# Conditioned transformer block on one core: reordered opening, later loads of w1 and w2, and the feed-forward bias computed in the last half batch

**Profile.** The page is one execution under the profiler, slowest core; times in us unless marked ns, Lnnn a source line. Parts: engine busy times, 40 slices in busy tenths (PEclk is TensorE's granted clock), DMA queues, the critical chain, the costliest instruction groups (busy, mean ns, idle before and its releaser), DMA issues.

```text
span 728.2 us, 13984 instructions
## 1 busy us (share of the span) xinstructions
PE 699.7 (96%) x4304; PEld 429.2 (59%) x4304; DVE 486.2 (67%) x937; ACT 445.5 (61%) x830; POOL 273.3 (38%) x234
## 2 busy tenths in 40 slices
PE   7999999999999999999999999999999999999997
PEld 7865434445444444444444544534378999999996
DVE  4167697887888888879788788788233545445410
ACT  3202677767777776867776777777954454445542
POOL 3563207306215223420630620310054566646653
PEclk8675799999999999999999999999999999999999
DMA  8322331222112211222122212220000000000001
GB/s 308 100 59 70 128 78 47 52 66 58 46 48 59 69 45 44 62 66 49 44 59 65 53 44 56 63 60 2 3 1 1 30 30 7 22 29 29 29 1 58
DMA packets 25143, 38.93 MB, mean 53 GB/s; under 512 B 6646, under 2 KB 10012, under 8 KB 25116
## 3 DMA queue, kind: packets, MB, share of 16 engines
q1 hardware_dynamic: 22876, 32.82, 17.4%
q10 hardware_dynamic: 2240, 5.77, 2.0%
HBM read 8.67 MB, written 4.19 MB: 18 GB/s over the span
## 4 chain that ended last, share of the span: by engine, by line
PE 77%; DVE 12%; issue 5%; ACT 1%; SPq 1%; POOL 1%; DMA 1%; DVEq 1%; ACTq 0%
PE work L848 14%; PE scores L848 12%; PE pv L916 12%; PE shifted L952 12%; PE scores L934 8%; DVE neg_max L754 7%; PE shifted L1129 6%; PE pv L1129 3%; PE scores L1129 3%; PE work L905 1%; PE work L867 1%; ACT probs L497 1%; SPq L310 1%; DVE at_lo L636 1%; PE pv L1004 1%
## 5 line engine op out<-in xcount | busy, mean ns | idle before, releaser
L754 DVE TENSOR_REDUCE neg_max<-scores 128x1 f32<-128x512 f32 x512 | 330.5, 683 | 89.3 <-PE scores L934 88.6
L497 ACT ACTIVATE probs<-shifted 128x512 f32<-128x512 f32 x504 | 276.7, 601 | 78.3 <-PE shifted L952 75.9
L934 PE MATMUL scores<-k_stack,q_stack 48*128 48x512 f32 x512 | 199.7, 473 | 12.8 <-DVE neg_max L754 9.5
L952 PE MATMUL shifted<-q_stack,k_stack 50*128 50x512 f32 x504 | 195.7, 459 | 0.1
L952 PEld LDWEIGHTS shifted<-q_stack,k_stack 50*128 50x128 f32 x504 | 81.2, 186 | 126.4 <-ACT probs L497 106.0
L916 PE MATMUL pv<-probs,v_ones 128*32 128x512 f32 x1024 | 137.3, 608 | 0.8 <-ACT probs L497 0.7
L433 POOL TENSOR_TENSOR q_stack<-probs,q_stack 128x512 fp32r<-128x512 f32 x64 | 82.8, 1299 | 99.7 <-ACT probs L573 94.7
L934 PEld LDWEIGHTS scores<-k_stack,q_stack 48*128 48x128 f32 x512 | 81.1, 191 | 33.3 <-DVE neg_max L754 25.6
L570 ACT ACTIVATE q_stack<-scores,b_now 128x512 fp32r<-128x512 f32 x64 | 44.1, 690 | 87.0 <-PE scores L848 87.0
L342 POOL TENSOR_TENSOR rstd<-mean_var,eps 128x4 f32<-128x4 f32 x16 | 3.2, 201 | 169.1 <-DVE mean_var L600 169.1
L356 POOL TENSOR_TENSOR q_hi<-q_lo,zero 128x512 fp32r<-128x512 f32 x16 | 16.6, 1039 | 95.9 <-ACT q_lo L460 95.9
(11 more groups left out here) (171 smaller groups left out, 1182.3 us busy)
## 6 DMA issues: line engine op xcount, KB each, us to landing
q_stack<-q_hi SPq DMA_DIRECT2D x128, 64.0 KB, 2.3
k_stack<-k_hi SPq DMA_DIRECT2D x128, 64.0 KB, 2.2
q_stack<-q_lo SPq DMA_DIRECT2D x64, 64.0 KB, 2.3
k_stack<-k_lo SPq DMA_DIRECT2D x64, 64.0 KB, 2.3
out_dram<-resid ACTq DMA_DIRECT2D x8, 512.0 KB, 2.7
probs<-in_L_cond_w_dram SPq DMA_DIRECT2D x2, 1024.0 KB, 9.5
resid<-in_x_dram SPq DMA_DIRECT2D x1, 2048.0 KB, 7.8
resid<-in_x_dram SPq DMA_DIRECT2D x1, 1536.0 KB, 14.8
```

The source lines that it names most:

```text
L497: act.activation(probs[:, kt % 2, h, :], bank[:, :], ACT.Exp, scale=float(HD) ** -0.5).then_inc(exp_ok, 1)
L754: dve.tensor_reduce(neg_max[:, g % 2, col:col + 1], score_bank(g, t)[:, :], AX.X, ALU.max, negate=True).then_inc(max_ok, 1)
L934: pe.matmul(score_bank(g, t)[:, :], q_stack[rows, g, pair, P * qt:P * qt + P], k_stack[rows, g, pair, :], start=True, stop=True).then_inc( ...
L952: pe.matmul(shifted_bank(i, slot, t)[:, :], k_stack[rows, slot, pair, P * kt:P * kt + P], q_stack[rows, slot, pair, :], start=True, stop=T ...
```

**Starting point.**

- median of 3: 735.02 us (732.6 to 735.52)
- profiled execution: 730.31 us, span 728.2 us
- busy, TensorE (PE): 699.7 us, 96% of the span
- busy, VectorE (DVE): 486.2 us, 67%
- busy, ScalarE (ACT): 445.5 us, 61%
- busy, GpSimd (POOL): 273.3 us, 38%
- mean granted clock of TensorE, as a share of full speed: 0.962

**Reference program.**

```python
def block(x, t_emb, ...):
    residual = x
    xn = layernorm(x, ln1_w, ln1_b)
    shift_a, scale_a = jnp.split(t_emb @ wt_attn + bt_attn, 2, axis=-1)
    xn = xn * (1.0 + scale_a[:, None, :]) + shift_a[:, None, :]
    q = (xn @ wq + bq).reshape(B, S, H, hd).transpose(0, 2, 1, 3)   # k and v likewise
    scores = jnp.einsum('bhqd,bhkd->bhqk', q, k) / math.sqrt(hd)
    attn = jax.nn.softmax(scores, axis=-1)
    out = jnp.einsum('bhqk,bhkd->bhqd', attn, v).transpose(0, 2, 1, 3).reshape(B, S, D)
    x = residual + (out @ wo + bo)
    residual = x
    xn = layernorm(x, ln2_w, ln2_b)
    shift_f, scale_f = jnp.split(t_emb @ wt_ffn + bt_ffn, 2, axis=-1)
    xn = xn * (1.0 + scale_f[:, None, :]) + shift_f[:, None, :]
    h = jax.nn.gelu(xn @ w1 + b1, approximate=False)
    return residual + (h @ w2 + b2)
```

**Patch.** SP loads the condition and three vectors first; x of batch 0 goes to ScalarE's queue, ahead of the modulation weights, wq and wk. The low parts of wq, wk, wv and wo are made on GpSimd. The bias of q and k is computed with the shift as weights and wq, wk as moving side (rows of 8 by 256, turned back by four transposes). All four q and k projections of batch 0 come before the first score tile, and the four pieces of the v projection come into unit 0. For unit 0 ScalarE writes the high parts directly, VectorE makes the low parts, and the twelve stack loads are shared between SP's and ScalarE's queue. w1 and w2 are loaded behind those on SP's queue. The statistics and normalisation of batch 1 move ahead of unit 0. The eight pieces of the hidden bias between the score tiles of unit 0 go, as does a run of 16 dummy matmuls; instead the last half batch has two products of 512 columns, two copies and eight small transposes.

```diff
+        def values_at(i):
+
+            return ((0, 0), (0, 8)) if isinstance(i, int) and i == 0 else ((1, 0), (1, 4))
...
-            sp.dma_start(resid[:, 0, :, :], x_v[:, 0, :].rearrange("p (t d) -> p t d", t=T)).then_inc(x_in[0], 16)
             sp.dma_start(cond_rows, cond).then_inc(cond_in, 16)
-            for name, v, n in vectors:
-                sp.dma_start(attn[at[name]:at[name] + n, 0, 0:P],
-                             v.rearrange("(n p) -> n p", p=P)).then_inc(vec_in, 16)
+            for name, v, n in vectors[0:3]:
+                sp.dma_start(soon_rows[at[name]:at[name] + n, :],
+                             v.rearrange("(n p) -> n p", p=P)).then_inc(soon_in, 16)
             sp.dma_start(attn[0:C, 1, 0:P], bq.rearrange("(n p) -> n p", p=P)).then_inc(qk_rows_in, 16)
             sp.dma_start(attn[C:2 * C, 1, 0:P], bk.rearrange("(n p) -> n p", p=P)).then_inc(qk_rows_in, 16)
+            for name, v, n in vectors[3:]:
+                sp.dma_start(late_rows[at[name] - n_soon:at[name] - n_soon + n, :],
+                             v.rearrange("(n p) -> n p", p=P)).then_inc(late_in, 16)
+            sp.wait_ge(raw_in, 32)
             for n, w in ((2, wv), (3, wo)):
                 sp.dma_start(w_raw[:, n, :, :], w.rearrange("(c p) f -> p c f", p=P)).then_inc(raw_vo_in, 16)
+            sp.dma_start(wt_raw[:, 1, :, :], wt_ffn.rearrange("(c p) f -> p c f", p=P)).then_inc(wt_in[1], 16)
+            sp.dma_start(resid[:, 1, :, :], x_v[:, 1, :].rearrange("p (t d) -> p t d", t=T)).then_inc(x_in[1], 16)
             sp.dma_start(bo_bc[:, :], bo.rearrange("(a d) -> a d", a=1).to_broadcast([P, D])).then_inc(bc_in, 16)
             sp.dma_start(b2_bc[:, :], b2.rearrange("(a d) -> a d", a=1).to_broadcast([P, D])).then_inc(bc_in, 16)
-            sp.dma_start(w1_raw, w1.rearrange("(c p) f -> p c f", p=P)).then_inc(mlp_in, 16)
-            sp.dma_start(w2_raw, w2.rearrange("(f p) d -> p f d", p=P)).then_inc(mlp_in, 16)
-            sp.dma_start(resid[:, 1:4, :, :],
-                         x_v[:, 1:4, :].rearrange("p b (t d) -> p b t d", t=T)).then_inc(x_in[1], 16)
...
+                    if isinstance(u, int) and u in (2, 3):
+                        sp.wait_ge(scores_ok, TILES * (u - 2) + 1)
...
-                        sp.wait_ge(bias_ok, 3)
-                        sp.wait_ge(w_lo_ok, 4)
-                        sp.dma_start(resid[:, 4:B, :, :],
-                                     x_v[:, 4:B, :].rearrange("p b (t d) -> p b t d", t=T)).then_inc(x_in[2], 16)
+                        sp.wait_ge(bias_ok, 2)
+                        sp.wait_ge(w_lo_ok, 2)
+                        sp.dma_start(resid[:, 2:B, :, :],
+                                     x_v[:, 2:B, :].rearrange("p b (t d) -> p b t d", t=T)).then_inc(x_in[2], 16)
...
+            def load_first(stack, part, n):
+                for e in range(2):
+                    row, head = HALF * e + HD * n, PAIRS * HD * e
+                    sp.dma_start(stack[row:row + HD, 0, :, :].bitcast(F32),
+                                 part[head:head + PAIRS * HD, 0, :].bitcast(F32)).then_inc(stack_in[0], 16)
+
             sp.wait_ge(consts_ok, 1)
-            load_stacks(0, 0, 0, 0)
+            sp.wait_ge(qk_ok, 1)
+            load_first(q_stack, q_hi, 0)
+            load_first(q_stack, q_hi, 1)
+            sp.wait_ge(first_lo_ok, 1)
+            load_first(q_stack, q_lo, 2)
+            sp.wait_ge(first_lo_ok, 2)
+            load_first(k_stack, k_lo, 1)
+            sp.dma_start(w1_raw, w1.rearrange("(c p) f -> p c f", p=P)).then_inc(mlp_in, 16)
+            sp.dma_start(w2_raw, w2.rearrange("(f p) d -> p f d", p=P)).then_inc(mlp_in, 16)
...
+            weight_lo(0)
+            weight_lo(1)
+            plain_weight_lo(2)
+            plain_weight_lo(3)
...
+            inverse_root(1, stats_ok, var_eps_ok, rstd_ok)
+            normalise(1)
+            split_qk(0, 2)
+            split_qk(0, 3)
+            ffn_modulation()
+            pool.wait_ge(mlp_hi_ok, 2)
+            pool.tensor_tensor(w1_lo[:, :, :], w1_raw, w1_hi[:, :, :].bitcast(F32), ALU.subtract).then_inc(mlp_lo_ok, 1)
+            pool.tensor_tensor(w2_lo[:, :, :], w2_raw, w2_hi[:, :, :].bitcast(F32), ALU.subtract).then_inc(mlp_lo_ok, 1)
...
-            for n, w in enumerate((wt_attn, wt_ffn)):
-                act.dma_start(wt_raw[:, n, :, :], w.rearrange("(c p) f -> p c f", p=P)).then_inc(wt_in[n], 16)
-                act.dma_start(w_raw[:, n, :, :], (wq, wk)[n].rearrange("(c p) f -> p c f", p=P)).then_inc(raw_in, 16)
+            act.dma_start(resid[:, 0, :, :], x_v[:, 0, :].rearrange("p (t d) -> p t d", t=T)).then_inc(x_in[0], 16)
+            act.dma_start(wt_raw[:, 0, :, :], wt_attn.rearrange("(c p) f -> p c f", p=P)).then_inc(wt_in[0], 16)
+            for n, w in enumerate((wq, wk)):
+                act.dma_start(w_raw[:, n, :, :], w.rearrange("(c p) f -> p c f", p=P)).then_inc(raw_in, 16)
...
+            def take_first_qk(n, bank):
+                act.wait_ge(qk_mm, n + 1)
+                act.wait_ge(qk_bias_ok, 1)
+                act.activation((q_hi, k_hi)[n][:, 0, :], bank[:, :], ACT.Identity,
+                               bias=qk_bias_now[:, C * n:C * n + 1]).then_inc(qk_ok, 1)
...
-                            if (g, t) in ((1, 0), (1, 4)):
-                                take_v(i, int((g, t) == (1, 4)))
+                            if (g, t) in values_at(i):
+                                take_v(i, values_at(i).index((g, t)))
...
-            take_qk(0, 0)
-            take_qk(0, 1, shifted[1])
+            act.wait_ge(bias_rows_mm, 1)
+            act.copy(bias_rows, scores[1][0:B, :]).then_inc(bias_rows_ok, 1)
+            take_first_qk(0, work)
+            take_first_qk(1, shifted[1])
+            act.wait_ge(qk_ok, 2)
+            for n in (0, 2):
+                for e in range(2):
+                    row, head = HALF * e + HD * n, PAIRS * HD * e
+                    act.dma_start(k_stack[row:row + HD, 0, :, :].bitcast(F32),
+                                  k_hi[head:head + PAIRS * HD, 0, :].bitcast(F32)).then_inc(stack_in[0], 16)
+            take_qk(0, 2)
+            take_qk(0, 3, shifted[1])
             act.wait_ge(mlp_in, 32)
             act.copy(w1_hi[:, :, :], w1_raw).then_inc(mlp_hi_ok, 1)
             act.copy(w2_hi[:, :, :], w2_raw).then_inc(mlp_hi_ok, 1)
...
+            def take_first_qk(n, bank):
+
+                dve.wait_ge(qk_ok, n + 1)
+                k = C * n
+                dve.scalar_tensor_tensor((q_lo, k_lo)[n][:, 0, :], bank[:, :], qk_bias_now[:, k:k + 1],
+                                         (q_hi, k_hi)[n][:, 0, :].bitcast(F32), ALU.add,
+                                         ALU.subtract).then_inc(first_lo_ok, 1)
...
+            def take_hidden_rows(n):
+
...
+                dve.tensor_copy(hidden_sb[:, S * n:S * n + S], (scores[0], scores[2])[n][0:B, :]).then_inc(hidden_rows_ok, 1)
...
-                            if g == 0 and t % 2 == 1:
-                                hidden_bias(t // 2)
-                            if (g, t) == (1, TILES - 1):
-                                pe.wait_ge(bias_ok, 3)
-                            if (g, t) == (1, 0):
-                                pe.wait_ge(w_lo_ok, 4)
-                        if t % G == 0:
+                            if (g, t) == (0, 0):
+                                pe.wait_ge(w_lo_ok, 2)
+                                pe.wait_ge(bias_ok, 2)
+                                pe.wait_ge(mod_step, 8)
+                        if t % 2 == 0:
...
+                        if not live(i, B) and g == 0 and t in (6, 8):
+                            hidden_rows((t - 6) // 2)
+                        if not live(i, B) and (g, t) == (0, TILES - 1):
+                            turn_hidden()
...
-            def hidden_bias(m):
-
-                pe.wait_ge(mlp_in, 32)
-                pe.wait_ge(mod_step, 12)
-                for c in range(C):
-                    last = pe.matmul(pv[:, B * m:B * m + B], w1_raw[:, c, P * m:P * m + P], offs[:, 1, c, :],
-                                     start=(c == 0), stop=(c == C - 1))
-                if m == FT - 1:
-                    last.then_inc(bias_mm, 1)
+            def hidden_rows(n):
+
+                if n == 0:
+                    pe.wait_ge(max_ok, TILES * UNITS)
+                    pe.wait_ge(m_lo_ok, UNITS)
+                    pe.wait_ge(ffn_step, 7)
+                    pe.wait_ge(mlp_lo_ok, 2)
+                product((scores[0], scores[2])[n][0:B, :], [parts((offs_hi, offs_lo), ALL, 1, c, ALL) for c in range(C)],
+                        [parts((w1_hi, w1_lo), ALL, c, slice(S * n, S * n + S)) for c in range(C)]).then_inc(hidden_mm, 1)
+
+            def turn_hidden():
+
+                pe.wait_ge(hidden_rows_ok, 2)
+                for n in range(FT):
+                    last = pe.transpose(scores[0][:, B * n:B * n + B], hidden_sb[:, P * n:P * n + P], ident[0:B, 0:B])
```

(147 more changed lines are left out.)

94 lines of the change are left out of this document (52 added, 42 removed).

**Effect.** Run time went down by 1.3%.

The changed kernel takes 724.53 us (median of 4, 723.59 to 725.8), the kernel before in the same comparison 733.81 us (732.17 to 735.52): ratio 0.9874, 95% interval 0.9842 to 0.9907, so 9.3 us less. The profiled executions differ by less: 730.31 us before and 725.8 us after, spans 728.2 and 724.0 us.

The account below looks back on a forecast made before the run. The prediction took TensorE to bound the kernel nearly everywhere, and a serial chain through the last stack load the opening. It summed 5.5 + 7 - 2.5 - 1.5 = 8.5 us less, so 726.5 us, range 720 to 732.

Parts of the forecast that it names:

- The first score tile near 31 us, 5.5 us earlier: Opening: with shorter bias and stack issues on two queues, the first score tile starts near 31 us, 5 to 6 us earlier.
- not by 2.6: Opening: the bias of q and k shrinks from 24 matmuls (5.25 us) to twelve of 256 columns, about 2.6 us less.
- The 3 us held back for the projections that moved ahead: Opening: two projections moved ahead cost up to 2.86 us each, partly filling the stack wait; 3 us counted back.
- 7 us less in units 0 and 1: Unit 0 loses eight bias pieces and two projections, about 10 us; VectorE's 22 us floor for two units leaves 7.
- 2.5 us of waiting for v: Unit 0, tile 8: ScalarE waits for w1 and w2 before the first v; TensorE may stall 2 to 3 us.
- the step that TensorE and not VectorE sets the pace here: Behind the first score tile, TensorE sets the pace, so unit 0's removed work, about 10 us, counts; 7 us expected through.
- 1.5 us for the last half batch: Last half batch: twelve matmuls of 512 columns and eight small transposes add about 3.5 us, of which 1.5 is counted.
- The forecast of 8.5 us: Whole kernel: the total saving, 5.5 + 7 - 2.5 - 1.5 = 8.5 us less, giving 726.5 us.

**Why the prediction was right, and where its steps were not.**

The forecast was 726.5 us (720 to 732) and faster; measured were 724.53 us, ratio 0.9874 (0.9842 to 0.9907). The direction was right, and so was the place of the gain, the opening; several terms were not.

**Main cause.** The opening is shorter, and that is more than what the change loses later. The first score tile starts at 28.10 us instead of 36.65, and the third unit of score tiles (unit 2) at 61.43 us instead of 71.66: a lead of 10.2 us, of which 4.3 us are left at the first gelu. How the lead divides between the reordered opening and the eight pieces of the hidden bias that left unit 0 is not shown. With only the hidden bias moved and the old opening kept, the kernel took 727.7 us against 730.76 and led by 4.2 us at unit 2; but 4.0 us of that arose in unit 1, where TensorE had the same work at a granted clock of 0.80 instead of 0.51, and 2.1 us in unit 0, after 1.9 us lost ahead of it. The granted clock of TensorE stands beside the shorter work as a second cause, sized here only from above. Its mean over the first 85 us is the third number from the end, before and then after:

```profile
0.00:85.00 85.00, 77.43 (x326) 55.88 (x327) 43.57 (x104) 22.51 (x39) 35.76 (x33) 0.68 0.44 140
```

```profile
0.00:85.00 85.00, 73.00 (x324) 44.99 (x324) 49.46 (x103) 30.50 (x57) 40.97 (x48) 0.74 0.50 147
```

The difference of 0.06 over 85 us is 5 us at full clock, an estimate of the most that it can have given: half of the lead of 9.8 us at unit 5. The changed kernel was at a mean of 0.969 in all its timed executions, the kernel before at 0.955 to 0.968 in 26 timed executions, so the fuller clock comes with the change; which part of the change brings it, no run shows. The added dummy matmuls do not: without them the changed kernel took 722.16 us against 729.98, its clock full up to 24.9 us all the same, and the kernel before with them took 729.48 us, unchanged.

**The first score tile near 31 us, 5.5 us earlier: too little.** It started 8.55 us earlier, at 28.10 us. The bias of q and k fell by 3.9 us (5.25 to 1.40), not by 2.6. In the kernel before with added dummy matmuls its 24 old matmuls took 2.58 us at full clock, so about 2.7 us of the fall go with the clock and 1.2 us with the new form. The stack issues began 6.8 us earlier. The 3 us held back for the projections that moved ahead were not needed: TensorE finished them and still waited 1.40 us for the last stack load.

**7 us less in units 0 and 1, less 2.5 us of waiting for v: 1.9 us came.** From the first maximum of unit 0 to that of unit 2 it took 32.5 us instead of 34.4. The stretch before, then after:

```profile
37.22:71.66 34.44, 33.06 (x111) 21.06 (x111) 24.16 (x46) 4.96 (x9) 16.90 (x14) 0.60 0.27 66
```

```profile
28.90:61.43 32.53, 26.30 (x68) 14.23 (x68) 21.48 (x35) 7.18 (x9) 19.96 (x19) 0.50 0.46 124
```

TensorE's busy time (the first column behind the length) fell by 6.8 us, though the bias pieces (5.8 us) and the two projections (4.4 us) were 10.2 us of its chain. The granted clock was 0.50 after and 0.60 before; that the lower clock took the missing 3.4 us is argued from these rows, and no run tests it. TensorE's idle time rose by 4.9 us, from 1.4 to 6.2. Of the 6.2 us, 3.1 are the wait for v, near the forecast; with the two casts of w1 and w2 put behind the copies of v the kernel took 721.21 us, and unit 2 started 3.0 us earlier. Another 2.7 us are seven waits for VectorE's maxima, where before four took 1.4 us. So the step that TensorE and not VectorE sets the pace here holds only in part: with less work on TensorE, VectorE's maxima came onto the path.

**1.5 us for the last half batch: 3.0 us.** The two products and the transposes were taken to fall half into slack, from TensorE's busy time of 9.03 of 10 us. Without the product the stretch from the last maximum to the first gelu fell from 27.4 to 24.3 us and the kernel took 721.38 us. In the trace the two products stand on the chain of waits with 1.48 and 1.49 us, each ahead of the sums of values or the shifted scores that follow, and the transposes with 0.58 us; the idle time lay elsewhere, where ScalarE's exponentials were the chain (516 to 523 us in the trace before).

**Not foreseen: 2.5 us in batches 1 to 6.** The diff also puts GpSimd's split of k ahead of the normalisation in every batch behind the first, which the prediction did not price. VectorE's copy of four bias columns then takes 1.72 us instead of 0.44 in six batches, since it ends only with GpSimd's 1.90 us subtraction. With the old order alone put back the copies took 0.44 us, the loss of 0.42 us per batch was gone, and the kernel took 721.75 us. The Trainium skill, SBUF — State Buffer, section "SBUF: two separate sides", says that VectorE and GpSimd share a pair of ports as an exclusive lock: of a GpSimd operation and a VectorE operation in a two-port mode or with two inputs in SBUF, the one that starts first holds the pair for its whole instruction, and the other is blocked (with two inputs only beside a GpSimd operation that reads SBUF). These rows agree, down to the common end of the two operations; that the copy ran in a two-port mode no run shows.

**The sum.** In the traces: 10.2 us of lead at unit 2, less 0.4 us in unit 2, less 2.5 us to GpSimd's order, less 3.0 us in the last half batch, 4.3 us at the first gelu and 4.2 us at the end. The forecast of 8.5 us had 2.8 us too little for the opening and 7 us too much for the rest (2.6 us in units 0 and 1, 1.5 us in the last half batch, 2.9 us that it did not price), so it was 4.2 us too much for the traces. That it lies near the 9.3 us of the medians is luck: the timed executions of the kernel before, 732.17 to 735.52 us, were slower than its traced one of 730.31 us. The three costs are not all that is to be had back: each of the three runs that removed one of them came out near 721.5 us, and no run removed two.

**What to carry to other kernels.**

Price every reordering that a diff makes inside a loop, also on an engine that is far from busy: GpSimd, 38% busy, cost 2.5 us here through its place beside one small copy. Work that waits for a late load belongs behind the work that others wait for on the same engine, as the casts of w1 and w2 behind the copies of v (3 us). Work that moves to a stage whose slowest engine seems to be another one is not free for that; in the last half batch 3.1 of 3.5 us were paid. And look at the granted clock of both traces, stage by stage, before a gain is put down to work that was moved: where one edit alone seemed to win 4.2 us, 4.0 us arose in a unit that it left as it was.

**What the runs showed of the hardware.**

A small operation of VectorE can last as long as the GpSimd operation beside it: a copy of 128x4 that took 0.17 us in the opening and 0.44 us in the loop of the kernel before took 1.72 us beside GpSimd's 1.90 us, and a cast of 128x16 that took 0.17 us before took 4.43 us beside GpSimd's 4.52 us. A subtraction of 128x16 with both inputs in SBUF took 4.42 us in the same way. The maxima, which read PSUM, kept their 683 ns.

The granted clock of TensorE differed between executions of the same kernel before: in one comparison its 13 runs went from 726.08 us at a mean of 0.968 to 735.45 us at 0.955, with 731.44 to 732.23 us at 0.959, 729.49 to 730.51 us at 0.961 to 0.963 and 728.06 us at 0.968. The four runs of the changed kernel were all at 0.969, 723.59 to 725.8 us. So a part of the 9.3 us goes with the clock; against the medians of the later comparisons (730.76 and 729.98 us) the changed kernel's 724.53 us would be 5.5 to 6.2 us less, and against the two executions of the kernel before at 0.968, 1.5 to 3.5 us. That is a correlation, and no run here set the clock.
